# A decoder layer on one core: scan items split and spread over the units, the head of the feed-forward in the last two units, row loads ahead of K moves, and one widening copy moved from ScalarE to GpSimd

## The chip, the core and the metric

The kernel runs on one core of a Trainium2 chip. The metric is device time in microseconds (us) of that core; the time of a kernel is the median of its runs. TensorE is called PE here, VectorE DVE, ScalarE ACT, GpSimd POOL, and SyncE, which only issues DMAs here, SP.

## What is computed

One decoder layer over x (4 batches, 256 positions, 256 features) with three residual parts: attention (32 query heads, 8 key heads, rotary embedding, causal), a selective state space scan over a context, gated by the normalised x, and an int-weight feed-forward.

```python
x = x + _L0_attn_ref(_layernorm(x, axis=-1), L0_attn_Wq, L0_attn_Wk, L0_attn_Wv, L0_attn_Wo)
x = x + _L0_xattn_ref(ctx_1024, _layernorm(x, axis=-1), ...)
x = x + _L0_ffn_ref(_layernorm(x, axis=-1), ...)
# in the second line, for 16 states n and 256 channels e:
    dA = jnp.exp(d_t[..., None] * A)
    state = state * dA + (d_t * u_t)[..., None] * B_t[:, None, :]
    y_t = jnp.einsum('ben,bn->be', state, C_t)
    # after the scan
    y = (y + D[None, :, None] * u) * jax.nn.silu(z)
```

## The kernel before

**Units.** Attention is cut into 32 units (`UNITS`), one for each batch and key head, so each has four query heads. All engines run one Python loop over units from -2 to 31, each with its own instruction queue in written order, and semaphores between them. In unit u, PE transposes the probabilities of u (`transpose_p`), makes the scores of u + 2 (`scores`), a projection into a filler slot (`mid_fill`: K in units with u % 4 = 0, V with u % 4 = 2, transposes of x with u % 8 = 3), the output projection of u - 2 (`out_project`), turns the reciprocal row sums into the layout of the result (`replicate`), makes the values of u (`values`), and last the Q projection of u + 4. ACT copies the transposed probabilities out of PSUM (`copy_pt`), makes the exponentials of u + 2 (`exps`), copies the result of `replicate` (`copy_rep`), and widens 1/rowsum of u + 1 from 8 columns to 512 (`widen`), which `replicate` of u + 1 reads.

**DVE in a unit**, in this order: rotary products of q u + 3 (`rope`, L754), reciprocals (L773), the negated maxima of the scores of u + 2 (`negmax`, L765), the first scan item's `drive` (L835), in every fourth unit the rotary product of K (L756), the item's `scan` (L843), `scale_attn` (L872), which needs PE's `values` and ACT's `copy_rep`, the item's `times_c` (L849), then any further items whole, and last small extra work of some units.

**Scan items.** There are 32 scans (16 states n = v // 2, two halves e = v % 2 of the channels), each over 1024 columns (`L`, four batches). An item is one scan, or half of one (two batches): `ITEMS` lists (v, first column, last column) and `PER_UNIT` how many a unit does. Before, items 0 to 19 are whole and one stands in each of units 3 to 22; scans 20 to 31 are done as first halves, two in each of units 23 to 28, and as last halves, of which three, three and two stand in units 29, 30 and 31 (`IN_LOOP`), and four behind the loop. An item is written in `state[:, e]`; `decay` of ACT (`decays`, L569) goes into `decay[:, e]`, for last halves into the room of weights that are no longer needed (`wq_flat`, `xt_flat`).

**Adding up.** POOL adds the finished item to y by an accumulating DMA (`add_y`). It stands in POOL's queue one unit later than the item, behind the rotary addition of q (`add_rope`, L432), which waits for DVE's `rope` of that unit. `drive` of an item waits until the item that last stood in its part of `state` has landed in y. For whole items that is the item two units earlier.

**Rows.** The rows B and C of state n, spread over 128 partitions, stand in `bc[:, n % 2]`. SP loads those of n + 2 when the second item of n is done (`next_bc`). SP's queue also carries the moves of K (`move_k`: 16 DMAs of 64 KB in every fourth unit, each group of four waiting for POOL's addition of K), and they stand ahead of that unit's `next_bc`.

**The end.** Behind the loop comes the feed-forward, batch by batch: `gate_z` multiplies y by silu(z), `transpose_gz`, `sum_x2` adds and takes statistics, `ffn_rstd` on POOL, `norm_x2`, `transpose_x2`, `copy_x2t` on ACT, `split_x2`, `gate_up` on PE, `gates` on ACT, `hidden` on DVE, `down` on PE, `result` and the store. Batch 0 begins when the loop is over, and its part on DVE has the four remaining items in it.

## Time and profile before

| what | value |
|---|---|
| median of 3 runs (lowest to highest) | 461.94 us (459.89 to 463.06) |
| the profiled execution: its time | 460.07 us |
| its span, first to last instruction | 458.0 us |
| busy: PE, DVE, ACT, POOL | 401.3, 350.8, 273.5, 114.8 us |
| mean granted clock of PE | 0.946 of full |

Busy time says how full an engine is over the whole span, not who sets the pace at one place; for that the rows below are taken from single stretches. The time of an execution is some 2 us more than its span, here 2.07 us.

### The profile page before, as it was taken

What the parts mean: (1) busy time and instruction counts of PE and PEld (TensorE: products, weight loads), DVE (VectorE), ACT (ScalarE), POOL (GpSimd) and SP (SyncE); (2) the same over time, 40 slices, a digit from 0 to 9 for tenths busy, and PEclk for the clock granted to TensorE, in tenths of its full rate; (3) what the DMA queues carried; (4) which work ended last, traced back from release to release, by engine and by line L of the source; (5) the groups of instructions that cost most, each with busy time, mean ns of one, the idle gap of its engine ahead of it and who ended that gap; (6) DMA issues with size and microseconds to landing.
All of it is one profiled execution on the core that took longest, in us unless ns stands there. A gap on an engine that the chain in (4) does not pass through costs nothing.

```text
span 458.0 us, 8690 instructions
## 1 busy us (share of the span) xinstructions
PE 401.3 (88%) x3188; PEld 319.2 (70%) x3188; DVE 350.8 (77%) x448; ACT 273.5 (60%) x789; POOL 114.8 (25%) x122
## 2 busy tenths in 40 slices
PE   5969989799999999999999999884995765778996
PEld 3754677688888888888888888763884543556774
DVE  3785667998899999899998987828687878685431
ACT  3274996577767787776777877652666860314220
POOL 3421211151143214115322411422015223220000
PEclk9989999999999999999999999995897979597999
DMA  8858530157946865763674476373344485220000
GB/s 174 162 101 236 147 86 1 61 123 140 315 104 134 223 148 100 174 160 64 159 209 78 104 165 148 72 154 97 64 77 83 77 190 108 52 46 24 24 23 23
DMA packets 51385, 53.00 MB, mean 116 GB/s; under 512 B 29992, under 2 KB 35312, under 8 KB 51344
## 3 DMA queue, kind: packets, MB, share of 16 engines
q1 hardware_dynamic: 42976, 34.74, 29.5%
q0 software_dynamic: 6336, 16.78, 20.2%
q10 hardware_dynamic: 2032, 0.94, 0.8%
q8 instruction: 25, 0.41, 0.4%
q14 instruction: 16, 0.13, 0.1%
HBM read 26.36 MB, written 1.18 MB: 60 GB/s over the span
## 4 chain that ended last, share of the span: by engine, by line
PE 52%; issue 17%; DVE 12%; ACT 8%; POOL 5%; DMA 3%; SPq 2%; DVEq 0%; ACTq 0%; POOLq 0%
PE ps_p L1116 10%; PE ps_p L1205 7%; PE ps_s L1135 6%; PE ps_s L1309 5%; PE ps_r L1160 4%; PE ps_p L1324 4%; PE ps_r L1186 4%; ACT prob L536 3%; PE ps_p L1109 2%; PE ps_s L1139 2%; SPq L302 2%; DVE state L843 2%; DVE nmax L765 2%; PE ps_r L1171 2%; PE ps_r L1190 2%
## 5 line engine op out<-in xcount | busy, mean ns | idle before, releaser
L536 ACT ACTIVATE prob<-ps_s,nmax 128x256 f32<-128x256 f32 (+1 forms) x256 | 104.7, 431 | 31.8 <-DVE nmax L765 31.7
L432 POOL TENSOR_TENSOR rq<-tmp 128x512 f32<-128x512 f32 x32 | 41.5, 1298 | 197.8 <-DVE tmp L754 197.6
L543 ACT ACTIVATE scr<-ps_r 128x512 f32<-128x512 f32 x96 | 54.1, 596 | 50.6 <-PE ps_r L1160 50.3
L1160 PE MATMUL ps_r<-ident,prob 128*128 128x128 f32 x384 | 55.7, 281 | 18.4 <-ACT scr L543 8.4
L765 DVE TENSOR_REDUCE nmax<-ps_s 128x4 f32<-128x1024 f32 x64 | 57.9, 946 | 16.3 <-PE ps_s L1139 16.3
L1116 PE MATMUL ps_p<-xt_all,wq 128*128 128x256 f32 x256 | 64.3, 394 | 0.0
L1205 PE MATMUL ps_p<-wo,attn_t 128*128 128x256 f32 x256 | 63.6, 393 | 0.0
L1160 PEld LDWEIGHTS ps_r<-ident,prob 128*128 128x128 f32 x384 | 46.2, 145 | 24.6 <-ACT scr L543 9.4
L843 DVE TENSOR_TENSOR_SCAN state<-decay,state 128x1024 f32<-128x1024 f32 (+1 forms) x32 | 60.5, 1890 | 2.6 <-ACT decay L569 1.7
L1135 PE MATMUL ps_s<-kt,rq 32*128 32x128 f32 (+1 forms) x1024 | 53.2, 343 | 6.1 <-ACT prob L536 4.6
L536 ACT ACTIVATION_READ_ACCUMULATOR prob<-ps_s,nmax 128x1 f32 x256 | 55.4, 217 | 0.0
L1135 PEld LDWEIGHTS ps_s<-kt,rq 32*128 32x128 f32 x1024 | 45.5, 191 | 13.8 <-issue 10.9
L1116 PEld LDWEIGHTS ps_p<-xt_all,wq 128*128 128x128 f32 x256 | 46.9, 192 | 10.8 <-issue 5.2
L1205 PEld LDWEIGHTS ps_p<-wo,attn_t 128*128 128x128 f32 x256 | 49.3, 199 | 6.6 <-issue 0.2
L835 DVE TENSOR_TENSOR state<-du,bc 128x512 f32<-128x512 f32 (+1 forms) x44 | 40.7, 924 | 11.7 <-DMA bc<-bc_scratch 10.4
L849 DVE TENSOR_TENSOR state<-state,bc 128x512 f32<-128x512 f32 (+1 forms) x44 | 42.8, 974 | 0.5
L754 DVE TENSOR_TENSOR tmp<-ps_p,tab 128x1024 f32<-128x1024 f32 x32 | 38.9, 1215 | 2.9 <-PE ps_p L1116 2.7
L1186 PE MATMUL ps_r<-scr,vv 128*64 128x256 f32 x256 | 40.1, 392 | 0.0
L872 DVE TENSOR_TENSOR attn_t<-ps_r,scr 128x512 f32<-128x512 f32 x32 | 21.8, 680 | 23.0 <-PE ps_r L1190 19.3
L569 ACT ACTIVATE decay<-delta,a_neg 128x1020 f32<-128x1020 f32 (+1 forms) x32 | 31.6, 988 | 12.6 <-DVE state L843 6.4
L682 ACT ACTIVATE kt<-ps_s,sgu 128x256 f32<-128x256 f32 (+1 forms) x24 | 11.4, 473 | 32.2 <-PE ps_s L1309 31.7
L550 ACT ACTIVATE scr<-ps_r 128x512 f32<-128x512 f32 x32 | 19.4, 606 | 16.5 <-PE ps_r L1171 16.5
(118 smaller groups left out, 554.7 us busy)
## 6 DMA issues: line engine op xcount, KB each, us to landing
bc<-bc_scratch SPq DMA_DIRECT2D x20, 512.0 KB, 4.8
y<-state POOLq DMA_DIRECT2D x20, 512.0 KB, 5.5
kt<-rk SPq DMA_DIRECT2D x124, 64.0 KB, 2.0
bc<-bc_scratch SPq DMA_DIRECT2D x24, 256.0 KB, 4.4
y<-state POOLq DMA_DIRECT2D x24, 256.0 KB, 3.9
wq<-wqkv_t SPq DMA_DIRECT2D x32, 64.0 KB, 2.5
wo<-wo_t SPq DMA_DIRECT2D x2, 1024.0 KB, 7.2
xs<-x SPq DMA_DIRECT2D x4, 256.0 KB, 3.4
```

Source lines behind the costliest of these rows:

```text
L432: nc.gpsimd.tensor_tensor(o, tmp[:, r % 2, 0, :].rearrange("p (c s) -> p c s", c=2), tmp[:, r % 2, 1, :].rearrange("p (c s) -> p c s", c=2 ...
L536: nc.scalar.activation(prob[:, r, h, lo:hi], ps_s[:, h, lo:hi], ACT.Exp, bias=nmax[:, r, t, h:h + 1], accum_out=rsum[:, r, t, h:h + 1]).th ...
L543: nc.scalar.activation(pt[:, f, :], ps_r[:, f % 2, :], ACT.Copy).then_inc(pt_copied, 1)
L765: nc.vector.tensor_reduce(nmax[:, r, t, :], ps_s[:, :, a:z], AX.X, ALU.max, negate=True).then_inc(nmax_done, 1)
L835: nc.vector.tensor_tensor(state[:, e, region(i)], du[:, e, lo:hi], bc[:, n % 2, 0, lo:hi], ALU.mult).then_inc(drive_done, 1)
L843: nc.vector.tensor_tensor_scan(s_i, decay_of(i), s_i, 0.0, ALU.mult, ALU.add).then_inc(decay_free, 1)
L849: nc.vector.tensor_tensor(s_i, s_i, bc[:, (v // 2) % 2, 1, lo:hi], ALU.mult).then_inc(hc_done, 1)
L1116: last = nc.tensor.matmul(o, lhs, xt, start=(k == 0), stop=(k == KT - 1))
L1135: nc.tensor.matmul(ps_s[:, h, lo:lo + keys], rq[a:z, r, c, t * P:(t + 1) * P], kt[a:z, u % RING, c, 0:keys], start=(t == 1 and c == 0), st ...
L1160: last = nc.tensor.transpose(ps_r[:, f % 2, k * P:(k + 1) * P], src, ident[:])
L1186: last = nc.tensor.matmul(o[:, pair * S:(pair + 1) * S], v, pt[:, pair, odd * S:(odd + 1) * S], start=True, stop=False)
L1205: last = nc.tensor.matmul(ps_p[:, 1, t * HID:(t + 1) * HID], attn_t[:, u % 4, k, t * P:(t + 1) * P], wo[:, 2 * g + k, :], start=(g == 0 an ...
```

## The change

Eight things, which the diff's core shows. (1) The items are made by `scan_items`: one whole item's worth (two halves) in units 3 to 22, but one and a half in units 6, 8, 12, 14, 18 and 20 (`LONG_UNITS`), so that scans 4, 5, 11, 12, 18 and 19 are done in halves that follow one another; first halves of scans 23 to 31 in units 23 to 26 (2, 3, 2, 2), last halves in units 27 to 31 (2, 2, 2, 2, 1). No item is left behind the loop. The waits of `drive` and `add_y` are worked out by `earlier`. (2) `gate_z(0)` and `sum_x2(0)` end DVE's unit 30, `norm_x2(0)`, `split_x2(0)` and `gate_z(1)` stand in unit 31; PE has `transpose_gz(0)` at the end of unit 30 and `transpose_x2(0)`, `gate_up(0)`, `transpose_gz(1)`, `transpose_x2(1)` and `down(0)` in unit 31. (3) `next_bc` stands ahead of `move_k`, and a group of K moves is cut in two halves in two units. (4) `widen` is on POOL, last in its unit. (5) `x_norm` of batches 1 to 3 and the dequantising of the gate and up weights go from DVE to ACT; POOL works out the shift for it. (6) The statistics of x1 are in three pieces, earlier. (7) The decays of last halves stand in units 28 (3) and 29 (4), the first of each directly behind `copy_pt(u, 0)`, and all lie in `wq_flat`; POOL's zeroing of its batch starts still stands in unit 28 behind `add_y`. (8) `silu_z(0)` stands in unit 29, no longer in 30.

```diff
+SPLIT = 23
+LONG_UNITS = (6, 8, 12, 14, 18, 20)
+FIRST_HALVES = {23: 2, 24: 3, 25: 2, 26: 2}
+LAST_HALVES = {27: 2, 28: 2, 29: 2, 30: 2, 31: 1}
+DECAYS_B = {UNITS - 4: 3, UNITS - 3: 4}
+def scan_items():
+    order, per = [], []
+    v, half = 0, 0
+    for u in range(UNITS):
+        at = len(order)
+        n = 0 if u < 3 or u >= 23 else 3 if u in LONG_UNITS else 2
+        while n:
+            if half == 0 and n >= 2:
+                order.append((v, 0, L))
+                v, n = v + 1, n - 2
+            else:
+                order.append((v, half * L // 2, (half + 1) * L // 2))
+                v, half, n = v + half, 1 - half, n - 1
+        per.append(len(order) - at)
...
             for u in range(UNITS):
-                if u % KG == 0 and u // KG + 1 < GROUPS:
-                    for i in range(KG):
-                        move_k(u // KG + 1, i)
+                for i in items(u - 1):
+                    next_bc(i)
                 if u in (1, 2):
                     load_x(u + 1)
-                for i in items(u - 1):
-                    next_bc(i)
+                if u % KG < 2 and u // KG + 1 < GROUPS:
+                    for i in (0, 1):
+                        move_k(u // KG + 1, u % KG * 2 + i)
...
+            def widen(u):
+                pool.wait_ge(rinv_done, u + 1)
+                if u:
+                    pool.wait_ge(rep_done, u)
+                nc.gpsimd.tensor_copy(rwide, rinv[:, u % 2, :, :]...to_broadcast([P, 2 * GRP, HD])).then_inc(wide_done, 1)
...
                 if u == UNITS - 4:
                     pool.wait_ge(proj_done, len(FILLS))
+                    z = wq_flat.rearrange("p i (b s) -> p (i b) s", s=S)[:, :, 0:1]
+                    nc.gpsimd.memset(z, 0.0).then_inc(decay_b, 1)
...
+                if -1 <= u < UNITS - 1:
+                    widen(u + 1)
+                if u == UNITS - 2:
+                    x1_rstd(1, LAST, 2)
+                    ffn_rstd(0, 3)
...
-                todo = [i for i in items(u) if i < FIRST_B]
+                at = FIRST_B + 2 + sum(n for w, n in DECAYS_B.items() if w < u)
+                todo = [i for i in items(u) if i < FIRST_B + 2] + list(range(at, at + DECAYS_B.get(u, 0)))
...
             def drive(i):
-                if 2 <= i < WHOLE + 4:
-                    dve.wait_ge(y_in[e], 16 * (min(i, WHOLE) // 2))
+                for k, m in enumerate(earlier(i, place)):
+                    if m:
+                        dve.wait_ge(y_in[e][k], 16 * m)
...
+                if u == UNITS - 2:
+                    x1_nmr(1, LAST, 3)
+                    gate_z(0)
+                    sum_x2(0)
+                if u == UNITS - 1:
+                    gate_z(1)
```

**DVE, units 8 and 9.** `state<-du,bc` is `drive`, `state<-decay,state` the scan, `state<-state,bc` is `times_c`, `tmp<-ps_p` the rotary product, `attn_t` is `scale_attn`. Before, one whole item in each:

```order
L843 SCALAR_TENSOR_TENSOR state<-decay,state 128x1024 [waits decay_done,drive_done]
L872 TENSOR_TENSOR attn_t<-ps_r,scr 128x512 [waits wo_done,rep_copied,pv_done]
L849 TENSOR_TENSOR state<-state,bc 128x1024 [waits decay_free]
L754 TENSOR_TENSOR tmp<-ps_p,tab 128x1024 [waits rope_add,proj_done]
L773 RECIPROCAL rinv<-rsum 128x8 [waits wide_done,exp_done]
L765 TENSOR_REDUCE nmax<-ps_s 128x4 [waits score_done]
L765 TENSOR_REDUCE nmax<-ps_s 128x4
L835 TENSOR_TENSOR state<-du,bc 128x1024 [waits y_in0,ssm_ready,bc_in1]
```

The same place now:

```order
L914 TENSOR_TENSOR state<-du,bc 128x1024 [waits y_in01,y_in00,y_in02,ssm_ready,bc_in1]
L922 SCALAR_TENSOR_TENSOR state<-decay,state 128x1024 [waits decay_done,drive_done]
L928 TENSOR_TENSOR state<-state,bc 128x1024 [waits decay_free]
L836 TENSOR_TENSOR tmp<-ps_p,tab 128x1024 [waits rope_add,proj_done]
L855 RECIPROCAL rinv<-rsum 128x8 [waits wide_done,exp_done]
L847 TENSOR_REDUCE nmax<-ps_s 128x4 [waits score_done]
L847 TENSOR_REDUCE nmax<-ps_s 128x4
L914 TENSOR_TENSOR state<-du,bc 128x1024 [waits y_in11,y_in10,y_in12,ssm_ready,bc_in1]
```

Unit 8 ends with a whole item behind the second half of scan 5, and the `drive` of unit 9 (scan 7, e = 1) waits also for `y_in12`, the landing of that half, which was done in unit 8; before, it waited for an item of unit 7.

**POOL, unit 9.** `rq<-tmp` is the rotary addition of q, `y<-state` is `add_y`, `scr<-rinv` is `widen`. Before:

```order
L432 TENSOR_TENSOR rq<-tmp 128x512 [waits score_done,rope_mul]
L443 DMA y<-state 128x1024 [waits y_in1,hc_done]
L402 TENSOR_SCALAR rstd<-mv 128x2 [waits ln_stat]
L405 TENSOR_TENSOR rstd<-rstd,half 128x2 [waits ln_var]
L432 TENSOR_TENSOR rq<-tmp 128x512 [waits score_done,rope_mul]
```

Now:

```order
L503 TENSOR_TENSOR rq<-tmp 128x512 [waits score_done,rope_mul]
L514 DMA y<-state 128x512 [waits y_in10,hc_done]
L514 DMA y<-state 128x1024 [waits y_in01,y_in02,y_in00,hc_done]
L466 TENSOR_SCALAR rstd<-mv 128x2 [waits ln_stat]
L469 TENSOR_TENSOR rstd<-rstd,half 128x2 [waits ln_var]
L473 TENSOR_SCALAR nmr1<-mv 128x2 [waits ln_rstd]
L476 TENSOR_TENSOR nmr1<-nmr1,rstd 128x2 [waits ln_mean]
L546 COPY scr<-rinv 128x512 [waits rep_done,rinv_done]
```

The half that unit 9's `drive` waits for is added behind the rotary addition of unit 9 itself; the widening stands last.

**PE, from the end of unit 30.** `ps_r<-ident,prob` are the transposes of P, `wo,attn_t` the output projection, `ps_s<-ident,kt` is `transpose_gz`, `kt,wgu` is `gate_up`. Before, from the last transposes of P on:

```order
L1160 MATMUL ps_r<-ident,prob 128x128 x12
L1205 MATMUL ps_p<-wo,attn_t 128x256 x4
L1171 MATMUL ps_r<-ident,scr 128x128 x4
L1186 MATMUL ps_r<-scr,vv 64x256 x2
L1190 MATMUL ps_r<-scr,vv 64x128 x2
L1186 MATMUL ps_r<-scr,vv 64x256 x2
L1190 MATMUL ps_r<-scr,vv 64x128 x2
L1205 MATMUL ps_p<-wo,attn_t 128x256 x4
L1284 MATMUL ps_s<-ident,kt 128x128 x4
L1205 MATMUL ps_p<-wo,attn_t 128x256 x4
L1296 MATMUL ps_r<-ident,kt 128x128 x4
L1309 MATMUL ps_s<-kt,wgu 128x256 x8
```

Now:

```order
L1363 MATMUL ps_s<-ident,kt 128x128 x4
L1229 MATMUL ps_r<-ident,prob 128x128 x12
L1375 MATMUL ps_s<-ident,kt 128x128 x4
L1274 MATMUL ps_p<-wo,attn_t 128x256 x4
L1240 MATMUL ps_r<-ident,scr 128x128 x4
L1255 MATMUL ps_r<-scr,vv 64x256 x2
L1259 MATMUL ps_r<-scr,vv 64x128 x2
L1255 MATMUL ps_r<-scr,vv 64x256 x2
L1259 MATMUL ps_r<-scr,vv 64x128 x2
L1274 MATMUL ps_p<-wo,attn_t 128x256 x4
L1390 MATMUL ps_s<-kt,wgu 128x256 x16
L1363 MATMUL ps_s<-ident,kt 128x128 x4
```

`transpose_gz(0)` stands ahead of unit 31's transposes of P, `transpose_x2(0)` behind them, and two of six tiles of `gate_up(0)` ahead of the last output projection.

## Rows read from the trace of the kernel before

**Rows 1.** Busy time by stretch: us, PE, PEld, DVE, ACT, POOL, clock, DMA.

```profile
95.00:213.00 118.00, 118.00 (x1066) 98.56 (x1062) 108.30 (x112) 87.52 (x270) 36.00 (x30) 1.00 0.65 155
380.00:412.00 32.00, 21.66 (x112) 15.57 (x111) 25.84 (x48) 5.48 (x11) 9.28 (x12) 0.84 0.35 65
```

**Rows 2.** Chain that ended last, units 5 to 7: start, us, what.

```profile
95.35 1.92 PE ps_p L1116 x8
104.27 1.92 PE ps_p L1116 x8
114.91 1.92 PE ps_p L1116 x8
```

**Rows 3.** Timeline, DVE and POOL in unit 16: start, us, instruction [idle before].

```profile
205.94 1.22 DVE L754 TENSOR_TENSOR tmp<-ps_p,tab 128x1024 f32<-128x1024 f32 x1
...
208.87 1.22 DVE L835 TENSOR_TENSOR state<-du,bc 128x1024 f32<-128x1024 f32 x1
...
210.00 1.22 DVE L756 SCALAR_TENSOR_TENSOR tmp<-ps_p,tab 128x1024 f32<-128x1024 f32 x1
...
211.13 2.28 DVE L843 TENSOR_TENSOR_SCAN state<-decay,state 128x1024 f32<-128x1024 f32 x1
211.31 3.17 POOL L432 TENSOR_TENSOR rk<-tmp 128x512 f32<-128x512 f32 x1 [1.98 <-DVE tmp L756]
...
213.33 0.67 DVE L872 TENSOR_TENSOR attn_t<-ps_r,scr 128x512 f32<-128x512 f32 x1
...
213.91 1.65 DVE L849 TENSOR_TENSOR state<-state,bc 128x1024 f32<-128x1024 f32 x1
...
215.48 1.21 DVE L754 TENSOR_TENSOR tmp<-ps_p,tab 128x1024 f32<-128x1024 f32 x1
```

**Rows 4.** Timeline, DVE and POOL in unit 23.

```profile
274.78 1.23 DVE L754 TENSOR_TENSOR tmp<-ps_p,tab 128x1024 f32<-128x1024 f32 x1
...
277.31 0.86 POOL L443 DMA_DIRECT2D y<-state  x1
...
284.38 0.69 DVE L835 TENSOR_TENSOR state<-du,bc 128x512 f32<-128x512 f32 x1 [1.31 <-DMA y<-state]
...
286.98 1.22 DVE L754 TENSOR_TENSOR tmp<-ps_p,tab 128x1024 f32<-128x1024 f32 x1
```

**Rows 5.** Page, DMA issues: KB each, median us from issue to landing.

```profile
y<-state POOLq DMA_DIRECT2D x20, 512.0 KB, 5.5
...
y<-state POOLq DMA_DIRECT2D x24, 256.0 KB, 3.9
```

**Rows 6.** Timeline, SP and DVE in unit 25.

```profile
295.77 8.81 SPq L302 DMA_DIRECT2D kt<-rk  x12
...
310.69 0.69 DVE L835 TENSOR_TENSOR state<-du,bc 128x512 f32<-128x512 f32 x1 [9.93 <-DMA bc<-bc_scratch]
```

**Rows 7.** Groups of instructions by line and shape: POOL's copy.

```profile
L455 POOL COPY prob<-wk 128x256 f32<-128x256 f32 x2 | 0.7, 393 | 0.4 <-DMA wk<-wqkv_t 0.4
```

**Rows 8.** Timeline, start of unit 28.

```profile
342.53 1.19 DVE L754 TENSOR_TENSOR tmp<-ps_p,tab 128x1024 f32<-128x1024 f32 x1
...
346.14 0.77 POOL L482 MEMSET wq<- 128x16 f32 x1
```

**Rows 9.** Timeline, from DVE's unit 30 to the last batch.

```profile
365.19 0.20 DVE L773 RECIPROCAL rinv<-rsum 128x8 f32<-128x8 f32 x1
...
370.20 1.28 ACT L668 ACT_TABLE_LOAD   x1
...
373.12 1.11 PE L1160 MATMUL ps_r<-ident,prob 128*128 128x128 f32 x4 [4.25 <-ACT scr L543]
...
409.01 1.05 PE L1309 MATMUL ps_s<-kt,wgu 128*128 128x256 f16 x8
...
428.47 1.05 PE L1309 MATMUL ps_s<-kt,wgu 128*128 128x256 f16 x8
...
442.10 5.53 PE L1309 MATMUL ps_s<-kt,wgu 128*128 128x256 f16 x48
```

More of the change, by code:

```diff
@@ L44 @@
 NPAR = DC + 3 + NS
[L46 to L53 removed]
+SPLIT = 23
+SPLIT_N = (SPLIT + 1) // 2
+LONG_UNITS = (6, 8, 12, 14, 18, 20)
[16 more added lines that the diff above has]
+        per.append(len(order) - at)
+    for part, table in ((0, FIRST_HALVES), (1, LAST_HALVES)):
+        v = SPLIT
+        for u, n in table.items():
+            for _ in range(n):
+                order.append((v, part * L // 2, (part + 1) * L // 2))
+                v += 1
+            per[u] = n
+    return order, per
+ITEMS, PER_UNIT = scan_items()
+FIRST_B = ITEMS.index((SPLIT, L // 2, L))
 def mid_fill(u):
@@ L637, in unit @@
                 for i in todo[1:]:
-                    decays(i)
-                at = FIRST_B + sum(n for w, n in DECAYS_B.items() if w < u)
-                for i in range(at, at + DECAYS_B.get(u, 0)):
                     decays(i)
@@ L983, in gate_z @@
                 nc.vector.tensor_tensor(gz, y[:, :, b * S:(b + 1) * S], sz, ALU.mult).then_inc(gz_done, 1)
-            for u in range(-2, UNITS):
-                unit(u)
             def sum_x2(b):
@@ L1030, in ffn @@
             def ffn(b, last):
-                if not last:
+                if not last and b:
                     gate_z(b + 1)
                 for i in range(HT):
-                    hidden(b, i)
-                    if i == 0 and not last:
+                    if b or i > 1:
+                        hidden(b, i)
+                    if i == (1 if b == 0 else 0) and not last:
                         sum_x2(b + 1)
@@ L1041, in ffn @@
                 if b == 0:
-                    item(IN_LOOP + 2)
-                    item(IN_LOOP + 3)
                     x1_stats(LAST, B)
-                    x1_nmr(LAST, B, 3)
+                    x1_nmr(LAST, B, 5)
                 result(b)
-            sum_x2(0)
-            item(IN_LOOP)
-            norm_x2(0)
+            for u in range(-2, UNITS):
+                unit(u)
+            for i in range(2):
+                hidden(0, i)
             add_attention(LAST)
-            split_x2(0)
-            item(IN_LOOP + 1)
             ffn(0, False)
@@ L1259, in unit @@
                     dt_project(1, 1)
+                if u == UNITS - 2:
+                    transpose_gz(0)
                 if u == UNITS - 1:
                     out_project(u - 1)
+                    gate_up(0, range(0, 2))
+                    transpose_gz(1)
+                    out_project(u)
+                    gate_up(0, range(2, HT))
+                    transpose_x2(1)
+                    down(0)
                 if u + 4 < UNITS:
@@ L1338, in _ @@
                 unit(u)
-            transpose_gz(0)
-            out_project(UNITS - 1)
-            pe.wait_ge(wq_done, 2 + HT)
-            transpose_x2(0)
-            ffn(0, False)
             for b in range(1, LAST):
```

248 lines of the change are left out of this document (129 added, 119 removed).

## The prediction

> **What bounds the kernel now.** I read the busy time by stretch first, then the chain that ended last, then single units in the timeline. From 95 to 213 us (about units 5 to 16) PE is busy for all of 118 us at the full clock and DVE for 108.3 [rows 1]; the chain runs through PE alone and gives PE's pitch: 8.92 us for a unit without a filler, 10.64 with a K or V projection [rows 2]. So PE sets the pace in the middle, and DVE is the next engine, close behind. In the end it is otherwise: from 380 to 412 PE is busy 21.66 of 32 us at a mean clock of 0.84, and DVE 25.84 [rows 1]. The last 120 us hold the time that can be had.
>
> What a unit costs DVE is read from starts in unit 16 [rows 3]: rotary product to drive 2.93, drive 1.13, K's rotary product 1.13, scan 2.20, scale 0.58, times C 1.2 (1.57 here, where POOL's K addition is in its way). That is 8.0 with a whole item and 9.6 with K's product. A half item done as a piece takes 2.60, from its drive to the next rotary product [rows 4]. So two halves make 2.93 + 0.58 + 5.2 = 8.7.
>
> **The middle.** Three stretches are alike: units 6 to 9, 12 to 15, 18 to 21. Units with one and a half items cost DVE 8.0 + 2.6 = 10.6, or 12.2 with K; that alone is little over PE's 10.64 except with K (1.6 over). But the halves shift who waits for whom. In unit 9 the drive of scan 7 waits for the second half of scan 5, done in unit 8 and added by POOL only behind unit 9's rotary addition. That issue comes 2.53 us after the rotary product (274.78 to 277.31 [rows 4]), a half lands 3.9 later [rows 5], so at 6.4, while the drive could start at 2.9: a stall of 3.5 us, and the same in units 15 and 21. In units 7, 13 and 19 the second half waits for a whole item of the unit before, issued at 2.53 and landing 5.5 later [rows 5], at 8.0; the unit then ends at 8.0 + 2.6 = 10.6, up to 12.2 as unit 23 did in the same position (274.78 to 286.98, with 1.31 of idle for y [rows 4]).
>
> Units 6 to 9: 10.6 + 10.6 + 12.2 + (6.4 + 1.13 + 2.20 + 0.58 + 1.2 + some 1.2 of statistics = 12.7) = 46.1. PE needs 10.64 + 8.92 + 10.64 + 8.92 = 39.1. DVE is 7.0 over. PE is not hit by all of it: DVE was idle 118 - 108.3 = 9.7 us in some 12 units [rows 1], 0.8 each, and two units' worth, 1.6, I take as the lateness that PE does not feel. Left are 5.4. Units 12 to 15 have K in 12 and dequantising in 15 and come to the same 5.4. Units 18 to 21 lack the last 1.2, and PE has transposes of x in 19: 4.0. **Middle: +14.8 us**, from +4 (if the landings come in time) to +20.
>
> **The widening on POOL.** POOL's copy of 256 columns takes 393 ns [rows 7], so 512 about 0.8 (estimate). Unit 16 shows that POOL and DVE get in each other's way: K's addition of 1.27 us elsewhere took 3.17 beginning with DVE's scan, and DVE's times C behind it 1.65 for 1.22 [rows 3]. The widened sums are needed a whole unit later, so POOL's delay of up to one scan (2.3) is covered by the 9 us until then. What DVE pays lies between 0 and 0.4 (that row) in each of about 12 units where DVE sets the pace: 0 to 5, and I take +2, since the scale reads PSUM and often stands between. ACT gains 0.6 a unit, off the path: 0, and it covers the two dequantisings and the normalisations there.
> The Trainium skill, page "SBUF — State Buffer", section "Who interferes with whom", says that a DVE instruction with two SBUF inputs and a GpSimd instruction that reads SBUF take turns on a shared port, each blocked for the other's whole length. By that rule each widening could cost DVE its full 0.8 estimated above, and the sum would be some 7 us higher than with my +2 at the most; the trace agrees that the two block each other (3.17 for 1.27), but shows the loss on DVE at 0.4.
>
> **Units 24 to 29.** Before, DVE's unit 24 began at 286.98 and its unit 30 at 365.19 [rows 4, 9]: 78.2 us. In it are 9.93 us of DVE waiting for rows B and C, which stood behind 8.81 us of K moves on SP [rows 6]. With the rows ahead of the moves that wait goes. What is late next is DVE itself: unit 24 has three halves and K, 2.93 + 0.58 + 7.8 + 1.5 = 12.8; unit 25 8.7 plus about 1 for a row load that now waits for eight moves (half of 8.81 and their start); 26 10.6 (PE and DVE alike, with statistics); 27 8.9; 28 8.8; 29 no rotary product, with statistics, 9.2. That is 60 and with 1 for small idle 61.
> **A new wait in unit 28.** The first decay of a last half now stands behind the first copy of P on ACT and waits for POOL's zeroing. The zeroing began 3.61 us after unit 28's rotary product and took 0.77 [rows 8], so it ends at 4.4. Behind the decay (0.7) queue ACT's other two copies (1.1) and the copy of the replicated sums (0.6), with PE's replicate and values (2.1) between: scale_attn is ready at about 8.3, DVE is there at 4.9. **+3.4**; bounds 0 and 5. Then 61 + 3.4 - 78.2 = **-13.8**.
>
> **Unit 30 to gate_up(1).** Before, from 365.19 to 409.01 [rows 9]: 43.8. Now: three decays (1.9), a table load (1.28 [rows 9]) and two silus (1.1) end ACT's unit 29 about 1.0 into DVE's unit 30; copies, PE's last transposes, out_project and values make scale_attn ready at 6.1. Then times C 0.6, an item 2.6, shift and gate 0.9, transposes 1.1 at the low clock, sum and statistics 1.7: unit 30 lasts 13.0. POOL's rstd 1.2, norm 0.7, transpose_x2 1.1 (16.0), out_project, replicate, values, out_project 6.5, two tiles 1.8, transposes 0.6, out_project 1.7: 26.6. Then the four tiles wait for hidden behind add_attention and sum_x2(1); down(0) begins at 32.5 and takes 6. gate_up(1) starts at 38.5, and 1 more for the low clock: 39.5. **-4.3**, bounds -12 (scale_attn not late, no gap) and +1.
>
> **The last batches.** Before, from 409.01 to the span's end 49.0. Batch 2 took 442.10 - 428.47 = 13.63 [rows 9] at the full clock, and from 442.10 to the end 15.9. Batch 1 lost 5.8 in waiting for y of the last items, which are now long landed: 43.2, **-5.8**; bounds -6.5 and -2.
> The early units: normalisation moves from DVE to ACT, 0, within 1 either way. Load order of x: behind other work, 0.
>
> **Sum** against the profiled execution: 14.8 + 2 - 13.8 - 4.3 - 5.8 = -7.1; 460.07 - 7.1 = 453.0. That execution lies 1.9 below the median shown (461.94), inside the runs' spread of 3.2. I forecast **452 us**.
>
> **Rivals.**
> 1. *The landings come in time.* If PE's own pace leaves DVE no earlier ready than y lands, the middle costs +4, not +15: 452 - 11 = 441. For it: in unit 23 the wait for y was only 1.31 [rows 4]. Against: in units 9, 15 and 21 the first drive waits, not the second.
> 2. *As 1, and ACT is not late in units 28 and 30*: another 3.4 and 4 less: 434.
> 3. *PE's clock.* Where PE had gaps such as that of 4.25 us [rows 9], the mean clock was 0.84 [rows 1], and work behind them went at the low of its two levels (4 transposes in 1.11 us [rows 9], which is what I use above behind the gap of unit 30). If the stalls of units 9, 15, 21 and 30 grow into such gaps, each costs some 2 to 3 more: 452 + 8 = 460, no change.
> 4. *Slower: the port.* If DVE is behind PE in nearly all of units 6 to 31 and each widening hits a two-input instruction of DVE for its whole 0.8 us, that is 26 x 0.8 = 21 instead of 2: 471. It decides from about 0.45 us a unit. Against: 0.4 in the row where a longer operation did it.
> 5. *The change doesn't do what it says*: row loads still late in unit 24 or 25, because the first eight moves stand ahead of unit 25's loads: +5, 457.
>
> **Chances.** Forecast 0.42 (its own range 447 to 457), rival 1 0.24, rival 2 0.08, rival 3 0.11, rival 4 0.07, rival 5 0.08. A difference of 1% (4.6 us) is about what runs of this kernel can tell from none. Faster than 457.3: nearly all of the forecast, rivals 1 and 2, and half of 5: 0.76. Within 1%: 0.15. Slower: 0.09. Range 437 to 461: rival 1 with its bounds and rival 3 in, rival 2 and 4 mostly out.
>
> **What would show it.** Right: DVE idle for `y<-state` ahead of a whole drive in units 9, 15 and 21, some 3 us each, and PE's pitch over those four units 44 to 45 us; a gap on ACT ahead of the first decay into `wq`; no wait for `bc` over 2 us; PE idle 4 us ahead of `transpose_gz(0)`; 43 us from gate_up(1) to the end. Wrong: PE's pitch in units 6 to 21 unchanged (rival 1), or DVE's times C and drive lengthened to over 1.6 in most units (rival 4).

## The result, and the profile after it

The change made the kernel slower: 472.74 us, median of 4 runs (472.20 to 480.87), against 461.00 (459.89 to 463.06) on the same chip. The ratio is 1.0245, with a 95% interval of 1.0193 to 1.0298. Runs of one kernel fall into faster and slower ones; a ratio uses the faster ones alone (here without 480.87), a median all of them. The profiled execution took 472.81 us with a span of 471.0, 12.7 us over the one before. The forecast was 452, its range 437 to 461.

The prediction cut the program into four stages. Their marks in the timeline before are [rows 4, 9]; these rows of the kernel after answer to them: DVE's unit 24, its unit 30, the start of `gate_up(1)`, and that of `gate_up(2)`.

```profile
319.79 1.22 DVE L836 TENSOR_TENSOR tmp<-ps_p,tab 128x1024 f32<-128x1024 f32 x1
...
390.17 0.17 DVE L855 RECIPROCAL rinv<-rsum 128x8 f32<-128x8 f32 x1
...
427.83 1.05 PE L1390 MATMUL ps_s<-kt,wgu 128*128 128x256 f16 x8
...
441.45 1.05 PE L1390 MATMUL ps_s<-kt,wgu 128*128 128x256 f16 x8
```

| stage | before | after | difference | predicted |
|---|---|---|---|---|
| to DVE's unit 24 | 286.98 | 319.79 | +32.8 | +16.8 (middle 14.8, widening 2) |
| units 24 to 29 | 78.21 | 70.38 | -7.8 | -13.8 |
| unit 30 to `gate_up(1)` | 43.82 | 37.66 | -6.2 | -4.3 |
| `gate_up(1)` to the end | 48.99 | 43.17 | -5.8 | -5.8 |
| sum | 458.0 | 471.0 | +13.0 | -7.1 |

The whole miss lies in the first two lines. In the first, the stretch of [rows 1], read again (columns as there), and the 12 us behind unit 9's drive:

```profile
95.00:213.00 118.00, 106.83 (x902) 87.73 (x904) 96.07 (x106) 73.50 (x226) 43.78 (x42) 0.94 0.63 152
152.00:164.00 12.00, 8.19 (x25) 6.59 (x26) 11.51 (x14) 3.40 (x11) 3.95 (x7) 0.57 0.55 149
```

PE was busy for all 118 us at the full clock before; now it is busy for 106.8 at 0.94, and DVE does not fill the hole: it too is less busy, 96.1 for 108.3. Both wait for something else. The waits of DVE from 95 to 300 us, units 5 to 21, say for what (us in total, times, the longest):

```profile
DVE state L914 <- DMA y<-state: 19.4, 7, 6.3
```

The timeline of unit 9, in which the prediction placed the first stall, shows it in full:

```profile
141.06 1.22 DVE L836 TENSOR_TENSOR tmp<-ps_p,tab 128x1024 f32<-128x1024 f32 x1
...
142.18 1.06 SPq L373 DMA_DIRECT2D bc<-bc_scratch  x2
...
142.36 1.27 POOL L503 TENSOR_TENSOR rq<-tmp 128x512 f32<-128x512 f32 x1 [6.65 <-DVE tmp L836]
...
143.34 8.97 SPq L366 DMA_DIRECT2D kt<-rk  x8
143.58 1.74 POOL L514 DMA_DIRECT2D y<-state  x2
...
150.41 1.23 DVE L914 TENSOR_TENSOR state<-du,bc 128x1024 f32<-128x1024 f32 x1 [6.33 <-DMA y<-state]
...
153.87 0.67 DVE L951 TENSOR_TENSOR attn_t<-ps_r,scr 128x512 f32<-128x512 f32 x1
...
154.59 1.97 PE L1229 MATMUL ps_r<-ident,prob 128*128 128x128 f32 x8 [4.38 <-DVE attn_t L951]
...
161.35 2.72 PE L1274 MATMUL ps_p<-wo,attn_t 128*128 128x256 f32 x8
```

The issue of the half item stands 2.52 us behind the rotary product, as predicted (2.53). But the half landed 6.7 us later, not 3.9, between a row load of two times 512 KB and the eight K moves that the change had put into this unit, with the whole item of unit 8 issued 0.9 us behind it. DVE waited 6.33 us; behind it PE stood for 4.38, and eight matmuls that take 1.89 at the full clock then took 2.72: the clock was at the lower of its two levels (1.2 GHz) for most of the next 12 us, 0.57 in the mean. From `scale_attn` to `scale_attn` unit 9 lasted 18.7 us instead of 9.6, unit 10 12.1 instead of 9.9. Units 15 and 21 repeat it:

```profile
223.48 1.23 DVE L914 TENSOR_TENSOR state<-du,bc 128x1024 f32<-128x1024 f32 x1 [4.12 <-DMA y<-state]
...
293.50 1.22 DVE L914 TENSOR_TENSOR state<-du,bc 128x1024 f32<-128x1024 f32 x1 [4.74 <-DMA y<-state]
```

The chain that ended last answers to [rows 2]: where it ran through PE alone in the middle, the page now gives waits for y a part of their own:

```profile
PE 36%; DVE 23%; issue 22%; ACT 8%; DMA 7%; POOL 4%; DVEq 0%; POOLq 0%; ACTq 0%
PE ps_p L1274 6%; DMA y<-state 6%; PE ps_p L1185 5%; PE ps_p L1405 5%; DVE state L922 4%; PE ps_s L1390 3%; ACT prob L607 3%; PE ps_p L1178 3%; DVE state L914 3%; DVE nmax L847 3%; DVE tmp L836 3%; PE ps_r L1255 2%; PE ps_s L1204 2%; PE ps_r L1229 2%; DVE state L928 2%
```

The page's DMA issues (KB each, median us to landing) moved little from [rows 5]. A median over the whole span does not show what three units met:

```profile
y<-state POOLq DMA_DIRECT2D x17, 512.0 KB, 5.3
...
y<-state POOLq DMA_DIRECT2D x30, 256.0 KB, 4.3
```

The same view for 140 to 152 us alone:

```profile
y<-state POOLq DMA_DIRECT2D x1, 512.0 KB, 9.0
y<-state POOLq DMA_DIRECT2D x1, 256.0 KB, 6.7
```

In the second stage the row wait of unit 25, 9.93 us in [rows 6], is down to 1.49. In unit 28 POOL's zeroing [rows 8] stands last, ACT's first decay waits for it, and PE for ACT; in unit 30 the table load and PE's wait for the gate are there as well:

```profile
337.61 0.69 DVE L914 TENSOR_TENSOR state<-du,bc 128x512 f32<-128x512 f32 x1 [1.49 <-DMA bc<-bc_scratch]
...
341.62 0.69 DVE L914 TENSOR_TENSOR state<-du,bc 128x512 f32<-128x512 f32 x1 [0.88 <-DMA y<-state]
...
342.35 2.27 DVE L922 TENSOR_TENSOR_SCAN state<-decay,state 128x512 f32<-128x512 f32 x1
...
366.35 1.22 DVE L836 TENSOR_TENSOR tmp<-ps_p,tab 128x1024 f32<-128x1024 f32 x1
...
370.03 0.77 POOL L561 MEMSET wq<- 128x16 f32 x1
...
370.84 0.72 ACT L634 ACTIVATE wq<-delta,a_neg 128x510 f32<-128x510 f32 x1 [5.97 <-POOL wq L561]
...
372.67 1.09 PE L1240 MATMUL ps_r<-ident,scr 128*128 128x128 f32 x4 [4.02 <-ACT scr L614]
...
388.01 1.28 ACT L751 ACT_TABLE_LOAD   x1
...
401.90 1.10 PE L1363 MATMUL ps_s<-ident,kt 128*128 128x128 f32 x4 [4.66 <-DVE kt L1057]
```

The widening, which answers to [rows 7], took 1.07 us in the mean over 32 (0.60 at the shortest). The groups by shape, with mean ns of one:

```profile
L546 POOL COPY scr<-rinv 128x512 f32<-128x512 f32 x32 | 34.3, 1072 | 41.7 <-PE ps_r L1240 41.7
...
L922 DVE TENSOR_TENSOR_SCAN state<-decay,state 128x512 f32<-128x512 f32 x23 | 29.9, 1301 | 0.9 <-ACT decay L634 0.2
```

### The profile page after: what moved, and what is told of

Same layout as the page of the kernel before. It is cut to its first block, busy times and chain, and to the rows that moved or that the text cites. A ratio compares the mean times of both kernels' runs of the same rounds, so it can differ in the third digit from the quotient of the medians.

```text
span 471.0 us, 8813 instructions
## 1 busy us (share of the span) xinstructions
PE 406.4 (86%) x3188; PEld 321.9 (68%) x3188; DVE 350.0 (74%) x450; ACT 262.3 (56%) x768; POOL 147.2 (31%) x164
## 4 chain that ended last, share of the span: by engine, by line
PE 36%; DVE 23%; issue 22%; ACT 8%; DMA 7%; POOL 4%; DVEq 0%; POOLq 0%; ACTq 0%
PE ps_p L1274 6%; DMA y<-state 6%; PE ps_p L1185 5%; PE ps_p L1405 5%; DVE state L922 4%; PE ps_s L1390 3%; ACT prob L607 3%; PE ps_p L1178 3%; DVE state L914 3%; DVE nmax L847 3%; DVE tmp L836 3%; PE ps_r L1255 2%; PE ps_s L1204 2%; PE ps_r L1229 2%; DVE state L928 2%
## 5 line engine op out<-in xcount | busy, mean ns | idle before, releaser
L614 ACT ACTIVATE scr<-ps_r 128x512 f32<-128x512 f32 x96 | 54.5, 598 | 70.2 <-PE ps_r L1229 70.1
L1229 PE MATMUL ps_r<-ident,prob 128*128 128x128 f32 x384 | 57.9, 290 | 19.7 <-DVE attn_t L951 9.4
L922 DVE TENSOR_TENSOR_SCAN state<-decay,state 128x512 f32<-128x512 f32 (+1 forms) x40 | 68.8, 1721 | 1.4 <-ACT decay L634 0.2
L1229 PEld LDWEIGHTS ps_r<-ident,prob 128*128 128x128 f32 x384 | 47.9, 150 | 27.6 <-DVE attn_t L951 10.5
L546 POOL COPY scr<-rinv 128x512 f32<-128x512 f32 x32 | 34.3, 1072 | 41.7 <-PE ps_r L1240 41.7
L514 POOL DMA_DIRECT2D y<-state x47 | 41.5, 971 | 18.3 <-DVE state L928 13.7
L1255 PE MATMUL ps_r<-scr,vv 128*64 128x256 f32 x256 | 41.1, 400 | 0.0
L634 ACT ACTIVATE decay<-delta,a_neg 128x510 f32<-128x510 f32 (+1 forms) x40 | 36.7, 921 | 6.1 <-DVE decay L899 6.1
```

Of the source, the lines that this page charges most:

```text
L614: nc.scalar.activation(pt[:, f, :], ps_r[:, f % 2, :], ACT.Copy).then_inc(pt_copied, 1)
L922: nc.vector.tensor_tensor_scan(s_i, decay_of(i), s_i, 0.0, ALU.mult, ALU.add).then_inc(decay_free, 1)
L1229: last = nc.tensor.transpose(ps_r[:, f % 2, k * P:(k + 1) * P], src, ident[:])
L1255: last = nc.tensor.matmul(o[:, pair * S:(pair + 1) * S], v, pt[:, pair, odd * S:(odd + 1) * S], start=True, stop=False)
```

## The experiments

The first 100 us differ from one execution to the next, whatever the kernel (at the end of this document). So the kernels are compared by stages from `scale_attn` of unit 5 on. Each number is the difference of two starts of that instruction in the timeline of the profiled execution, or of the last one and the span's end. All stages of a row come from that one execution, whose own time can lie off the median in the last column (widening on ScalarE 480.1, even middle 464.1, combined 451.7). Six kernels that are alike up to unit 22 all take 167.9 us there; behind unit 29 the seven that are all but alike lie between 86.0 and 88.1, so that a difference of 2 us there says little. The ratios are to the kernel before as it ran beside each group, at medians of 460.8 to 462.4.

| kernel | unit 5 to 22 | 22 to 29 | 29 to the end | sum | median us |
|---|---|---|---|---|---|
| before | 167.9 | 85.9 | 99.3 | 353.0 | 461.0 |
| after | 203.1 | 77.6 | 86.4 | 367.0 | 472.7 |
| widening on ScalarE | 204.9 | 77.7 | 86.7 | 369.3 | 478.8 |
| even middle | 167.9 | 95.9 | 88.9 | 352.7 | 460.8 |
| first item added early | 179.8 | 77.0 | 86.4 | 343.1 | 453.3 |
| before, rows first | 167.9 | 75.1 | 100.9 | 343.8 | 451.3 |
| combined | 167.9 | 69.4 | 99.8 | 337.1 | 443.5 |
| zeroing first | 202.7 | 72.7 | 87.1 | 362.5 | 468.5, one run |
| K moves whole | 200.4 | 84.4 | 86.0 | 370.8 | 476.6, one run |
| all added early, zeroing first | 179.8 | 74.0 | 88.9 | 342.7 | 452.8 |
| combined, second | 167.9 | 69.0 | 98.1 | 335.0 | 442.2 |
| adds ahead of the rotary addition | 179.0 | 74.1 | 86.3 | 339.3 | 453.9, one run |
| combined, widening on ScalarE | 167.9 | 71.1 | 96.8 | 335.7 | 449.1 |
| two moves | 178.8 | 72.9 | 88.1 | 339.7 | 447.3 |

**Widening on ScalarE.** This tests rival 4, which had named the time that came out.

```diff
-                if -1 <= u < UNITS - 1:      # POOL, last in its unit
-                    widen(u + 1)
+                if -1 <= u < UNITS - 1:      # ACT, behind copy_rep(u)
+                    widen(u + 1)
```

> The kernel after with the widening back on ScalarE, behind the copy of the replicated sums; nothing else is changed. Theory (the middle lost its time to waits for y and to PE's clock behind them, and the widening on GpSimd costs DVE a few tenths of a microsecond in some units): 3 to 5 us faster than the kernel after, 468 to 470 us, with DVE's waits for y within 3 us of the 20.3 us they were, and DVE's whole scans and products 0.1 us or less shorter in the mean. Rival (the shared port, 0.8 us in each of 26 units): 15 to 20 us faster, 453 to 458. Second rival (ScalarE, now late with 0.6 us more in a unit, gives it back): 472 to 475.

Ratio to the kernel before 1.0272 (1.0188 to 1.0357), for the kernel after 1.0245; by stages 2.3 us slower. DVE's half scans are back at their former length:

```profile
L922 DVE TENSOR_TENSOR_SCAN state<-decay,state 128x512 f32<-128x512 f32 x23 | 28.1, 1223 | 2.9 <-ACT decay L632 2.3
```

That is 23 times 78 ns, 1.8 us of DVE's time, all told 2.1 (350.0 against 347.9 busy). The two do hold each other up, but nothing of it came back at the end: the 3 to 5 us of the expectation were not there. ScalarE could have given back what DVE won (the second rival). DVE's waits for ScalarE's copy ahead of `scale_attn` were 2.4 us against 1.9, so that was little; where DVE sets the pace, no run separates the two. Rival 4 falls: its time of 471 was near the measured one, for a reason that has no part in it. Where PE sets the pace, the even middle shows it plainly: with the widening on POOL its units 5 to 22 take 167.9 us, as in the kernel before.

**Even middle.**

```diff
-SPLIT = 23
-LONG_UNITS = (6, 8, 12, 14, 18, 20)
-FIRST_HALVES = {23: 2, 24: 3, 25: 2, 26: 2}
-LAST_HALVES = {27: 2, 28: 2, 29: 2, 30: 2, 31: 1}
+SPLIT = 20
+LONG_UNITS = ()
+FIRST_HALVES = {23: 3, 24: 3, 25: 3, 26: 3}
+LAST_HALVES = {27: 2, 28: 3, 29: 3, 30: 2, 31: 2}
...
-DECAYS_B = {UNITS - 4: 3, UNITS - 3: 4}
+DECAYS_B = {UNITS - 4: 5, UNITS - 3: 5}
```

> The kernel after with one whole item in each of units 3 to 22 again (scans 0 to 19), so twelve first halves in units 23 to 26 (three each) and twelve last halves in units 27 to 31 (2, 3, 3, 2, 2); row order, halved K moves, widening and the front of the feed-forward as in the kernel after. Theory (the three long stretches cost 35 us): scale_attn from unit 5 to 22 takes 168 to 172 us as in the kernel before instead of 203, and the six halves that move behind unit 22 give back 6 times 2.6 = 16: 472.7 - 33 + 16 = 456, range 450 to 461. Rival (the widening on GpSimd slows every unit): the middle stays 10 us or more over the kernel before and the time is 463 to 470.

Ratio 0.9891 (0.9834 to 0.9948). The middle is back to the tenth, so all 35.2 us there need the long units: halved K moves, row order and widening cost nothing there without them. The other end of the bargain was dearer than expected: units 23 to 28 hold 17 halves for 13, which is 10.4 us of DVE's work, and from unit 22 to 29 took 95.9 us against 77.6. A unit that ends in two more halves lets the next rotary product come late, and PE's K projection waits for that (unit 24, which took 17.6 us from `scale_attn` to `scale_attn` for 10.7); unit 27 waits 4.47 us for y besides.

```profile
295.93 3.78 PE L1189 MATMUL ps_p<-xt_all,wk 128*128 128x256 f32 x8 [4.31 <-DVE tmp L840]
```

**First item added early.** In units 6 to 20 with two items POOL adds the first in its own unit.

```diff
-                for i in items(u - 1):
+                for i in items(u - 1)[EARLY(u - 1):]:      # 1 in units 6 to 22 with two items, else 0
                     add_y(i)
...
                     widen(u + 1)
+                for i in items(u)[:EARLY(u)]:
+                    add_y(i)
```

> The kernel after, but in units 6 to 20 with two items GpSimd adds the first of them in its own unit, behind the widening, and not one unit later behind the rotary addition. Theory (a late landing of y in units 7, 9, 13, 15, 19 and 21, with PE's gap and low clock behind it, is most of the 35 us): DVE's waits for y between 95 and 290 us fall from 14.7 to under 3 us, PE keeps the full clock in units 9 to 11 and 15 to 17, and the time falls by 14.7 and as much again up to a third: 450 to 458 us. Rival (DVE's own work in the long units, with GpSimd in its way, sets the time; waits for y fill gaps that would be there): the waits go but the time falls by under 8 us, 465 to 471.

Ratio 0.9772 (0.9698 to 0.9845): the kernel with the change and this mend is faster than the one before. The middle went from 203.1 to 179.8; of DVE's waits for y there, 19.4 us (the 14.7 of the expectation left out unit 21's 4.74), two of 0.5 and 0.4 are left. So 23.3 of the 35.2 us hung on the landings: 18.5 as waiting, and 4.8 net as what followed. Unit by unit, 9, 15 and 21 are 6.4, 3.7 and 4.3 us shorter, close to their waits, and the units behind them (10, 16, 17 and 22) another 5.9. PE's mean clock from 95 to 213 us is 1.00 again:

```profile
95.00:213.00 118.00, 111.61 (x1010) 92.30 (x1008) 107.32 (x115) 81.57 (x249) 47.85 (x45) 1.00 0.71 168
```

What is left, 11.9 us, is DVE's own work. Units 9, 15 and 21 now have no idle time on DVE and last 12.3, 12.8 and 12.8 us from `scale_attn` to `scale_attn` for 9.6 before, while units 8, 14 and 20 still wait 1.05 to 2.06 us for `values`. Six halves more are 6 x 2.6 = 15.6 us; as the change also took normalisation and dequantising off DVE, its busy time from unit 5 to 22 rose by 13.4 (153.4 to 166.8). Of that only 1.5 was covered, though DVE had been idle for 14.5 us of this stretch in the kernel before.

**Before, with rows first.** The kernel before, with this one edit.

```diff
+                for i in items(u - 1):
+                    next_bc(i)
                 if u in (1, 2):
                     load_x(u + 1)
+                if u % KG == 0 and u // KG + 1 < GROUPS:
+                    for i in range(KG):
+                        move_k(u // KG + 1, i)
```

> The kernel before with one edit: the row loads stand ahead of the K moves on SyncE in each unit. Theory: the wait of 9.93 us for rows B and C in unit 25 goes and what is late next in that unit takes 1 to 2 us; 461 - 8 = 453 us, range 450 to 456. Rival (K moves then come late, the scores of the next group wait for them, and PE's gap gives it back): 458 to 462 us.

Ratio 0.9749 (0.9701 to 0.9796): moving two statements is worth 10.8 us between units 22 and 29. In unit 25 DVE finds its rows there, and the row has no wait:

```profile
302.80 0.68 DVE L835 TENSOR_TENSOR state<-du,bc 128x512 f32<-128x512 f32 x1
```

**K moves whole.** The kernel after, with all four groups in the first of the two units again, behind the row loads.

```diff
-                if u % KG < 2 and u // KG + 1 < GROUPS:
-                    for i in (0, 1):
-                        move_k(u // KG + 1, u % KG * 2 + i)
+                if u % KG == 0 and u // KG + 1 < GROUPS:
+                    for i in range(KG):
+                        move_k(u // KG + 1, i)
```

> The kernel after, with the four groups of K moves in one unit again, still behind the row loads. So no K move stands in units 9 and 21. Theory (the half item's landing in units 9 and 21 is late since it shares the DMA engines with row loads and the second half of K moves): DVE's waits for y in units 9 and 21 fall from 6.3 and 4.7 to about the 4.1 of unit 15, which has no K moves and stays. Rival (the landing takes as long beside row loads alone; unit 9's wait is long since GpSimd issues late): 5.5 us or more in unit 9.

```profile
150.84 1.22 DVE L914 TENSOR_TENSOR state<-du,bc 128x1024 f32<-128x1024 f32 x1 [3.67 <-DMA y<-state]
...
223.89 1.23 DVE L914 TENSOR_TENSOR state<-du,bc 128x1024 f32<-128x1024 f32 x1 [4.05 <-DMA y<-state]
...
292.28 1.22 DVE L914 TENSOR_TENSOR state<-du,bc 128x1024 f32<-128x1024 f32 x1 [3.29 <-DMA y<-state]
...
341.51 0.69 DVE L914 TENSOR_TENSOR state<-du,bc 128x512 f32<-128x512 f32 x1 [8.10 <-DMA bc<-bc_scratch]
```

Units 9 and 21 wait 2.7 and 1.5 us less, unit 15, where no K moves stood, as long as before. In unit 9 the half landed 4.1 us behind its issue, not 6.7. So the second half of the K moves made two of the three landings later. What is left there, 3.3 to 4.1, is close to the 3.5 of the prediction: its stall was right for a landing that nothing disturbs but the row loads. The price: unit 25 waits 8.1 us for its rows again, behind a whole set of K moves in unit 24, and unit 6 waited 2.87 for rows, so the middle gained only 2.7.
The Trainium skill, page "DMA: Bandwidth & Descriptors", section "Issuing engines are not separate DMA queues", says that DMAs begun by different engines run on the same 16 engines and interleave; these three waits agree with that, at 2.7 us for eight K moves in unit 9. The price is not that of the K moves alone: in the next kernel the half goes out among eight K moves too, but ahead of the row load, and lands in 3.8 us.

**Adds ahead of the rotary addition.** The kernel after, two statements of POOL swapped.

```diff
+                for i in items(u - 1):
+                    add_y(i)
                 if u + 3 < UNITS:
                     add_rope(("q", u + 3))
-                for i in items(u - 1):
-                    add_y(i)
```

> The kernel after, where GpSimd issues the adds to y of the unit before ahead of the rotary addition of q, not behind it. Theory (2.5 us of each wait are the late issue): DVE's waits for y in units 9, 15 and 21 fall from 6.3, 4.1 and 4.7 by 1.5 to 2.5 each, and scale_attn of unit 5 to 22 from 203 to 193 to 197 us. Rival (the rotary addition, now behind one or two issues of 0.9 us, delays PE's scores by as much as is won): 200 or more, with the waits shorter all the same.

Theory and rival both missed: the waits for y did not shrink by 2 us each, they are gone, and the middle takes 179.0 us (178.8 in the kernel with two moves below). I had counted the 2.5 us from the rotary product to the issue. But a queue that no longer stands at the rotary addition takes up the half item as soon as it is done:

```profile
145.23 0.87 POOL L514 DMA_DIRECT2D y<-state  x1 [1.01 <-DVE state L928]
...
149.57 1.22 DVE L836 TENSOR_TENSOR tmp<-ps_p,tab 128x1024 f32<-128x1024 f32 x1
...
149.95 0.85 POOL L514 DMA_DIRECT2D y<-state  x1 [3.85 <-DVE state L928]
...
152.50 1.22 DVE L914 TENSOR_TENSOR state<-du,bc 128x1024 f32<-128x1024 f32 x1
```

The half goes out at 145.23, 4.3 us ahead of unit 9's rotary product and not 2.5 behind it, and ahead of the row load too. It has 7.3 us until the drive, which shows no wait. The rotary addition behind the other issue delayed nothing on the path.

**Zeroing first.** The kernel after, with `memset` of the batch starts ahead of the rotary addition in unit 28.

```diff
+                if u == UNITS - 4:
+                    pool.wait_ge(proj_done, len(FILLS))
+                    z = wq_flat.rearrange("p i (b s) -> p (i b) s", s=S)[:, :, 0:1]
+                    nc.gpsimd.memset(z, 0.0).then_inc(decay_b, 1)
                 if u + 3 < UNITS:
                     add_rope(("q", u + 3))
```

> The kernel after, with GpSimd's zeroing of the decays' batch starts in unit 28 ahead of the rotary addition and of the two adds to y. Theory (ScalarE's copies of P queue behind the first decay, which waits for the zeroing): ScalarE's gap of 6 us ahead of that decay falls below 3, unit 28 from scale_attn to scale_attn takes 11 instead of 14.3 us, and the time falls by 3. Rival (unit 28 is long since DVE starts it late and has two items): unit 28 stays over 13.5 us.

Unit 28, from `scale_attn` to `scale_attn`, took 9.6 us instead of 14.3. The wait was on the path, and worth 4.7, not the 3.4 of the prediction.

**All added early, zeroing first.** The kernel with the first item added early, with the early adds in all units and the zeroing ahead of the rotary addition. The edit is shown against that kernel.

```diff
-    return 1 if 6 <= u < 23 and PER_UNIT[u] > 1 else 0
+    return max(len(items(u)) - 1, 0)      # and memset ahead, as above
```

> The kernel after, with its item plan, where GpSimd adds every item but a unit's last in its own unit (in all units, 23 to 30 too) and the zeroing stands ahead of the rotary addition in unit 28. Theory: the gain of the early adds in the middle (19 us), 3 for the zeroing and under 1 for the 0.7 us wait for y in unit 25: 453 - 4 = 449, range 446 to 453; from scale_attn of unit 5 to the end 339 to 341 us. Rival (GpSimd's adds behind the widening delay the next rotary addition in units 24 to 30): no gain over the early adds in the middle alone, 453 to 456.

Ratio 0.9765 (0.9724 to 0.9807), as for the early adds in the middle alone: the rival's number. Units 22 to 29 gained 3.0, but unit 25 waited 2.73 us for rows, and the end lost 2.6. What makes the end longer was not found.

**Two moves.** The kernel after, with the swap of adds and rotary addition, and the zeroing ahead of both.

> The kernel after with two moves in GpSimd's queue and nothing else: the adds to y ahead of the rotary addition of q, and in unit 28 the zeroing of the batch starts ahead of both. Theory (the first move took 24 us out of units 6 to 21 in a single look, the second 4.7 us out of unit 28): from scale_attn of unit 5 to the end of the span 335 to 339 us against 367 in the kernel after, and as fast as the combined kernels with their even middle, 440 to 450 us, wherever the first 100 us fall. Rival (with the adds to y first, the zeroing's wait for the last projection holds them up in unit 28, so that unit 28's second half or the next landing is late): the 339 us of the first move alone, 450 to 455 us.

Ratio 0.9612 (0.9571 to 0.9654). By stages 339.7, the rival's 339; the median of 447.3 is the theory's (440 to 450), since it also holds the first 100 us. Of the 4.7 us of unit 28 hardly 1.2 are left at unit 29, and the end is 1.8 longer, which is within the scatter. The rival's reason did not hold: unit 28 took 9.4 us, but with the adds ahead alone it had taken only 11.7, so there was less left to win. In unit 25 the row load is now what is late:

```profile
318.08 0.69 DVE L916 TENSOR_TENSOR state<-du,bc 128x512 f32<-128x512 f32 x1 [3.39 <-DMA bc<-bc_scratch]
```

**Combined, three kernels.** Even middle, two halves in each of units 23 to 28, and four behind the loop; early adds everywhere.

```diff
-FIRST_HALVES = {23: 2, 24: 3, 25: 2, 26: 2}
-LAST_HALVES = {27: 2, 28: 2, 29: 2, 30: 2, 31: 1}
-DECAYS_B = {UNITS - 4: 3, UNITS - 3: 4}
+FIRST_HALVES = {23: 2, 24: 2, 25: 2, 26: 2, 27: 2, 28: 2}
+LAST_HALVES = {29: 3, 30: 3, 31: 2, 32: 4}      # 32: behind the loop, in batch 0 of the feed-forward
+DECAYS_B = {UNITS - 3: 6, UNITS - 2: 4}
```

> What the runs so far point to: the kernel after with even middle units (scans 0 to 19 whole, one in each of units 3 to 22), two first halves in each of units 23 to 28, last halves 3, 3, 2 in units 29 to 31 and four behind the loop between the steps of batches 0 and 1; every item but a unit's last added to y by GpSimd in its own unit; the decays of last halves in units 29 and 30, silu of batch 0 in unit 30. Kept from the change: rows ahead of K moves, halved K moves, widening on GpSimd, the front of the feed-forward. Theory, from scale_attn of unit 5 to the end of the span: 167.9 to unit 22 as in the kernel before, 75 to 77 from unit 22 to 29 as in the kernel before with the rows first, and 86.4 behind it as in the kernel after, plus 2 to 4 for a half more in units 30 and 31: 333 us against 353 (before) and 367 (after), in time 441 us, range 436 to 446. Rival (the front is only early because few items stand in its way; four items behind the loop delay batch 1's y and the statistics): 346 us and more, 450 to 456.

Ratio 0.9572 (0.9537 to 0.9608). Units 22 to 29 were better than expected (69.4 for 75 to 77), the end worse (99.8 for some 89): it is as long as in the kernel before with rows first (100.9), which has the same items there and no front. So with the same items the front of the feed-forward gains 1 us here, and 3 in the second kernel below, hardly more than the scatter. With the front in both, the kernel after has 5 halves from unit 29's on where this one has 12, and is 13.4 us shorter there: that is where most of the gain of its end comes from. No kernel here had few items and no front. The timeline showed two places to mend, and the second kernel mends them:

```diff
-DECAYS_B = {UNITS - 3: 6, UNITS - 2: 4}
+DECAYS_B = {UNITS - 3: 3, UNITS - 2: 7}
...
                 if u == UNITS - 2:
                     x1_nmr(1, LAST, 3)
                     gate_z(0)
+                    item(todo[2])
                     sum_x2(0)
```

> The first combined kernel with two places mended: of the ten decays of last halves three instead of six stand at the end of ScalarE's unit 29 and seven in unit 30 (PE waited 4.9 us for a copy of P behind six of them), and the gate of batch 0 stands ahead of unit 30's third half item (PE waited 8.4 us for it), with GpSimd's rstd of x1 ahead of its adds to y. Theory: unit 30 starts 2 us sooner and the gate 2.6 and 0.9 sooner: 4 to 6 us less, 438 to 440 us. Rival (VectorE's items set the time from unit 29 to batch 1, wherever the gate stands among them): 442 to 444, no change.

442.22 us, ratio 0.9592 (0.9533 to 0.9651), 2.1 us less by stages and nothing that the runs can tell: nearer to the rival. PE's wait for the gate only fell from 8.41 to 6.13 us (first kernel, then second):

```profile
371.98 1.12 PE L1382 MATMUL ps_s<-ident,kt 128*128 128x128 f32 x4 [8.41 <-DVE kt L1070]
```

```profile
357.62 1.12 PE L1384 MATMUL ps_s<-ident,kt 128*128 128x128 f32 x4 [6.13 <-DVE kt L1072]
```

The third is the second with the widening on ScalarE, by the edit of the first experiment.

> The second combined kernel with the widening back on ScalarE behind the copy of the replicated sums. Theory (the widening costs on neither engine where PE sets the pace): the time of the kernel it is made from, within 2 us. Rival (GpSimd's widening does lengthen the path in units 23 to 31, where VectorE is full): 3 us or more faster. Second rival (ScalarE's copies of P come late in units 29 and 30): 2 us or more slower.

Two of its runs took 443.4 and 443.7 us and two 454.5 and 454.9, too far apart for a ratio; by stages 335.7 against 335.0. Here too no difference is seen.

## Why the prediction was wrong

**What bounds the kernel.** Right: PE sets the pace in the middle (unchanged at 167.9 us in every kernel with an even middle), and the time to be had lay in the last 120 us (10.8 us for one edit there).

**The middle, the step that failed.** The prediction had +14.8: three stalls of 3.5 us, 10.5 in all, and 4 for work. The stalls are in the units and behind the item that it named. Two of its terms were too small. The waits of DVE came to 19.4: 15.2 in units 9, 15 and 21 for the 10.5; 2.1 in units 7, 13 and 19, whose late landings the prediction had counted in the unit's length; and 2.1 in unit 12, which it had not seen. The step "a half lands 3.9 later" took the page's median, which comes from unit 23 on, where halves go out beside other halves and row loads of 256 KB. In unit 9 two row loads of 512 KB, a whole item and eight K moves were in flight beside it, and it took 6.7. The K moves, which the change itself had put there, account for 2.7 us in unit 9 and 1.5 in unit 21. And the step had no term for what follows a stall: 4.8 us, with PE's gaps and the lower clock behind them (0.57 in the 12 us behind unit 9's drive; 1.00 when the waits went). That was rival 3, priced at 2 to 3 a gap and measured at 1.6 for each of the three; it was left out of the sum with a chance of 0.11, though it follows from stalls that the sum had. The work cost 11.9, not 4. The prediction's own sums put it 3.5, 3.5 and some 2 us over PE's pace in the three stretches, and took 1.6 off each as lateness that PE does not feel; that allowance was not there. It had set DVE's sum against PE's for four units, but within a unit they wait for each other in turn (DVE for `values`, PE for the rotary product behind DVE's last item), so of 13.4 us more on DVE only 1.5 were hidden.

**The widening.** +2 was right for DVE's busy time (2.1), and no effect on the end was found. The two engines did hold each other up, in part: the copy of 0.60 us at the shortest took 2.07 and the scan of 1.22 beside it 1.67 in the rows below.

```profile
122.02 2.07 POOL L546 COPY scr<-rinv 128x512 f32<-128x512 f32 x1
122.03 1.67 DVE L922 TENSOR_TENSOR_SCAN state<-decay,state 128x512 f32<-128x512 f32 x1
```

The rule of the Trainium skill's page "SBUF — State Buffer", section "Who interferes with whom", by which the one that starts second is blocked for the whole length of the first, would have the scan 0.6 us late and the copy as long as alone; the trace has the scan 0.45 us longer here, 0.08 in the mean, and the copy longer too.

**Units 24 to 29.** -7.8 for -13.8. The row wait went as predicted (1.49 left). The new wait of unit 28 was there, and 4.7 for 3.4: `scale_attn` came 10.2 us behind the rotary product, not 8.3. The rest was taken too short: unit 24 lasted 13.3 us for 12.8, unit 25 12.2 for 9.7 (with 1.49 for rows, 0.88 for y and a scan of 2.27 instead of 1.22), unit 26 11.7 for 10.6.

**Unit 30 to the end.** Unit 30 to `gate_up(1)` took 37.7 for 39.5, and the last batches 43.2 for 43.2: batch 1 took 13.62 (441.45 - 427.83) for 19.46 before (428.47 - 409.01). The size was right, the reason only in part. Before, DVE waited 0.72 us for y; PE stood 3.52 for DVE's gate, which the last two items and that landing held up, and the 40 matmuls behind the gap took 6.95, for 4.65 in batch 2:

```profile
412.83 0.69 DVE L983 TENSOR_TENSOR kt<-y,kt 128x512 f32<-128x512 f32 x1 [0.72 <-DMA y<-state]
...
413.58 1.11 PE L1284 MATMUL ps_s<-ident,kt 128*128 128x128 f32 x4 [3.52 <-DVE kt L983]
...
414.49 6.95 PE L1309 MATMUL ps_s<-kt,wgu 128*128 128x256 f16 x40
```

The gain at the end is for the most part not the front's, which gave 1 to 3 us with the old items in the combined kernels. It goes with the few items left behind unit 29, and the room for those was made by the items that made the middle long.

**Rivals.** 1 and 2 (landings in time) did not happen, though two statements in POOL's other order make them happen, and rival 1's price of 4 us for the middle would still be 7 short (11.1 with the adds ahead). Rival 5's row loads did not decide.
